# Half of five experts' bias sums moved from TensorE to ScalarE and GpSimd

## The edit

For the first five experts TensorE makes only inner tiles 4 to 7 of the bias. Tiles 0 to 3 are multiplied by ScalarE (each partition of `w2` by its own entry of `b1`, times 32, as the later product with 1/32 sums all partitions), and GpSimd adds the four products into one, and that one to `b12p`. The two new helpers run in iterations 2, 3, 5, 6 and 7: ScalarE's between the tanh and the copy of the transposed output, GpSimd's behind `kept_rows`. The reload of a ring slot also waits for ScalarE's products. In iterations 1 to 7 the units are dealt 6, 4, 2 (twice 6, 2, 4) in place of 4, 6, 2 (twice 4, 4, 4).

```diff
-UNITS = [(0, 0, 0), (4, 6, 2), (4, 6, 2), (4, 4, 4), (4, 6, 2), (4, 6, 2), (4, 6, 2), (4, 4, 4), (4, 8, 4), (8, 4, 16)]
+UNITS = [(0, 0, 0), (6, 4, 2), (6, 4, 2), (6, 2, 4), (6, 4, 2), (6, 4, 2), (6, 4, 2), (6, 2, 4), (4, 8, 4), (8, 4, 16)]
...
+        half = arena[:, 4096:4096 + 4 * D].rearrange("p (t d) -> p t d", d=D)
+        half2 = arena[:, 4096 + 4 * D:4096 + 6 * D].rearrange("p (t d) -> p t d", d=D)
...
# SyncE, load_w(e)
+                if e - 2 < E - 3:
+                    sp.wait_ge(s_bh, e - 1)
...
# GpSimd
+            def b12_half(e):
+                pool.wait_ge(s_bh, e + 1)
+                if e:
+                    pool.wait_ge(s_bq, e)
+                pool.tensor_tensor(half2[:, :, :], half[:, 0:2, :], half[:, 2:4, :], ALU.add).then_inc(s_bs, 1)
+                pool.wait_ge(s_bs, 2 * e + 1)
+                pool.tensor_tensor(half2[:, 0, :], half2[:, 0, :], half2[:, 1, :], ALU.add).then_inc(s_bs, 1)
+                pool.wait_ge(s_bs, 2 * e + 2)
+                pool.wait_ge(s_b12, e + 1)
+                pool.tensor_tensor(b12p[:, e, :], b12p[:, e, :], half2[:, 0, :], ALU.add).then_inc(s_bq, 1)
...
                     kept_rows(k)
+                if 2 <= k < NJ and halved < min((sum(sum(u) for u in UNITS[:k]) + sum(UNITS[k][:2])) // 16, E - 3):
+                    b12_half(halved)
+                    halved += 1
...
# ScalarE
+            def b12_half_products(e):
+                act.wait_ge(s_w[e % 2], wl(e))
+                if e == 0:
+                    act.wait_ge(s_b1, 16)
+                    act.activation(b1p[:, :, :], b1c[:, 0:FT // 2, :], ACT.Copy, scale=32.0).then_inc(s_b1p, 1)
+                    act.wait_ge(s_b1p, 1)
+                else:
+                    act.wait_ge(s_bs, 2 * e)
+                for t in range(FT // 2):
+                    last = act.activation(half[:, t, :], ring[:, e % 2, 1, t, :], ACT.Copy, scale=b1p[:, t, e:e + 1])
+                last.then_inc(s_bh, 1)
...
                     tanh(k - 1)
                 w12_copies(k, 1)
+                if 2 <= k < NJ and halved < min((sum(sum(u) for u in UNITS[:k]) + sum(UNITS[k][:2])) // 16, E - 3):
+                    b12_half_products(halved)
+                    halved += 1
                 if 1 <= k <= NJ:
                     oT_copy(k - 1)
...
# TensorE, b12_sums(e)
-                for t in range(FT):
+                t0 = FT // 2 if e < E - 3 else 0
+                for t in range(t0, FT):
                     g = t % 4
-                    last = pe.matmul(b[32 * g:32 * (g + 1), :], b1c[:, t, e:e + 1].broadcast_to([P, 32]), ring[:, e % 2, 1, t, :], start=(t < 4), stop=(t >= 4),
+                    last = pe.matmul(b[32 * g:32 * (g + 1), :], b1c[:, t, e:e + 1].broadcast_to([P, 32]), ring[:, e % 2, 1, t, :], start=(t < t0 + 4), stop=(t >= 4),
                                      tile_position=(0, 32 * g))
...
# TensorE, bias(0)
-                    pe.wait_ge(s_b12, 5)
+                    pe.wait_ge(s_bq, 5)
```

More of the change, by code:

```diff
@@ L63, in block_kernel @@
         b12p = sb("b12p", [P, E, D])
-        b1c = sb("b1c", [P, FT, E])
+        b1c, b1p = sb("b1c", [P, FT, E]), sb("b1p", [P, FT // 2, E])
         wx_sb, wc = sb("wx_sb", [P, 2, D]), sb("wc", [P, 2, D])
@@ L157, in block_kernel @@
         s_third, s_warm = sem("third_tuple_ready"), sem("warm_ready")
+        s_b1p, s_bh, s_bs, s_bq = sem("b1p_ready"), sem("b12_half_products"), sem("b12_half_step"), sem("b12_half_added")
         s_zd, s_scat = sem("dispatch_zeroed"), sem("scattered")
@@ L328, in _ @@
             pool.memset(disp_i[:, T - 2:T, TOK], NTOK).then_inc(s_zero, 1)
+            def b12_half(e):
[8 more added lines that the diff above has]
+                pool.tensor_tensor(b12p[:, e, :], b12p[:, e, :], half2[:, 0, :], ALU.add).then_inc(s_bq, 1)
+            halved = 0
             for k in range(NJ + 3):
```

## The computation

```python
h = jnp.einsum('ecd,edf->ecf', disp, w1) + b1[:, None, :]
y = jnp.einsum('ecf,efd->ecd', h, w2) + b2[:, None, :]
# folded: y = disp @ (w1 @ w2) + (b1 @ w2 + b2), for every expert
```

## Where the time went without the edit

| | before |
|---|---|
| median of 3 runs | 211.97 us (211.38 to 212.06) |
| profiled execution | 212.31 us, span 210.6 us |
| PE busy | 191.2 us (91%) |
| DVE busy | 151.8 us (72%) |
| POOL busy | 111.0 us (53%) |
| ACT busy | 67.6 us (32%) |

### One profiled run, no edit

How to read it: one execution, slowest core, us unless ns; L and a number is a source line. 1 busy time by engine, 2 the same in 40 slices (tenths; PEclk the granted TensorE clock), 3 DMA queues, 4 the chain that set the end, 5 groups by cost and what they waited for, 6 DMA issues and landing times.

```text
span 210.6 us, 3301 instructions
## 1 busy us (share of the span) xinstructions
PE 191.2 (91%) x1026; PEld 145.4 (69%) x1026; DVE 151.8 (72%) x504; ACT 67.6 (32%) x179; POOL 111.0 (53%) x153
## 2 busy tenths in 40 slices
PE   6999999999999999999999999889999979999500
PEld 2768788687777877867786786676787767778300
DVE  0547265988798798899979879979748204699970
ACT  2123212341523241442143245123231162566440
POOL 2345135313757565578277547557462750467673
PEclk9999999999999999999999999999999999999975
DMA  6999999983714824002292185290375189712211
GB/s 187 284 366 429 293 378 418 395 301 92 311 40 107 325 84 150 3 0 100 50 353 100 50 277 195 103 364 37 124 227 228 49 256 360 284 37 92 81 36 52
DMA packets 12153, 40.10 MB, mean 190 GB/s; under 512 B 1901, under 2 KB 5249, under 8 KB 10824
## 3 DMA queue, kind: packets, MB, share of 16 engines
q1 hardware_dynamic: 9520, 34.41, 46.0%
q0 software_dynamic: 2096, 5.05, 6.6%
q10 hardware_dynamic: 520, 0.44, 0.7%
HBM read 28.62 MB, written 12.62 MB: 196 GB/s over the span
## 4 chain that ended last, share of the span: by engine, by line
issue 27%; POOL 24%; PE 23%; DVE 12%; DMA 8%; ACT 2%; POOLq 1%; SPq 0%; DVEq 0%
DMA slot_rows<-disp,slot 5%; PE psW L936 4%; POOL zw L295 4%; POOL hb L269 3%; PE psTB L850 3%; POOL x_sb L299 3%; POOL slot_rows L314 3%; POOL disp L263 3%; POOL rstd_b L259 2%; POOL rstd_y L259 2%; DMA wx_sb<-in_wx 2%; PE psKV L906 2%; DMA arena<-slot_rows 2%; POOL nmb L290 1%; DVE stats_z L774 1%
## 5 line engine op out<-in xcount | busy, mean ns | idle before, releaser
L936 PE MATMUL psW<-ring 128*128 128x256 f32 x256 | 60.3, 381 | 0.0
L936 PEld LDWEIGHTS psW<-ring 128*128 128x128 f32 x256 | 47.6, 190 | 6.7 <-issue 0.9
L314 POOL DMA_INDIRECT slot_rows<-disp,slot x16 | 16.2, 1015 | 12.7 <-issue 5.1
L384 POOL DMA_INDIRECT out_x<-disp,arena x16 | 16.5, 1029 | 6.9 <-issue 5.7
L263 POOL TENSOR_TENSOR disp<-xres,rows 128x512 f32<-128x512 f32 x8 | 10.3, 1286 | 16.6 <-DVE o_sb L597 16.6
L850 PE MATMUL psTB<-arena,wc 128*128 128x256 f32 x64 | 15.6, 386 | 1.2 <-DVE xres L559 1.2
L913 PE MATMUL psP<-wo_sb,oT 128*128 128x264 f32 x64 | 16.0, 393 | 0.0
L906 PE MATMUL psKV<-win_sb,hd 128*128 128x512 f32 x32 | 15.1, 593 | 0.0
L913 PEld LDWEIGHTS psP<-wo_sb,oT 128*128 128x128 f32 x64 | 11.7, 190 | 3.2 <-issue 1.3
L850 PEld LDWEIGHTS psTB<-arena,wc 128*128 128x128 f32 x64 | 11.6, 190 | 3.2 <-issue 1.9
L404 ACT ACTIVATE x1T<-psTB 128x512 f32<-128x512 f32 x8 | 4.8, 597 | 27.2 <-PE psTB L850 27.2
(11 more groups left out here) (172 smaller groups left out, 421.7 us busy)
## 6 DMA issues: line engine op xcount, KB each, us to landing
ring<-in_w12in SPq DMA_DIRECT2D x8, 2048.0 KB, 9.0
slot_rows<-disp SPq DMA_DIRECT2D x8, 514.0 KB, 7.5
arena<-slot_rows SPq DMA_DIRECT2D x7, 514.0 KB, 7.6
out_x<-x_sb SPq DMA_DIRECT2D x8, 256.0 KB, 4.0
arena<-in_x_fm SPq DMA_DIRECT2D x1, 1024.0 KB, 9.3
x_sb<-in_x_tok SPq DMA_DIRECT2D x1, 1024.0 KB, 11.4
win_sb<-in_win SPq DMA_DIRECT2D x1, 640.0 KB, 7.1
rows<-in_rows SPq DMA_DIRECT2D x1, 640.0 KB, 8.3
```

Of the source, the lines that this page charges most:

```text
L314: pool.indirect_dma_start(out=xdisp, out_offset=bass.IndirectOffsetOnAxis(ap=slot[:, l, j:j + 1], axis=0), in_=disp[:, l * NJ + j, :], in_ ...
L384: pool.indirect_dma_start(out=out_rows, out_offset=bass.IndirectOffsetOnAxis(ap=slots_i[:, e, s, TOK:TOK + 1], axis=0), in_=zo[:, c:c + D] ...
L936: mm = pe.matmul(AC[:, c * D:(c + 1) * D], ring[:, e % 2, 0, t, c * P:(c + 1) * P], ring[:, e % 2, 1, t, :], start=(t == 0), stop=(t == 7))
```

## A guess before measuring

It took a loop through both VectorE and TensorE to bound the eight-block stage. Three blocks gaining about 0.3 us and two nothing made 0.9 us off 211.97 us: 211.1 us, range 209.4 to 213.3.

## Measured

Run time went up by 4.8%.

The changed kernel takes 222.06 us (median of 4 runs, 221.17 to 223.92) beside 212.01 us for the kernel before on the same chip: a ratio of 1.0485, with a 95% interval of 1.0426 to 1.0544. It is 10 us slower. The profiled execution took 223.92 us, with a span of 222.2 us.

A forecast was written before the change was run, and what follows sets the result against it.

The forecast's parts named there:

- The bias product stands on the path, so about 0.5 us leaves it five times.: Eight-block stage, between attention output and its transposes: halving five bias products of 1.07 us saves 2.5 us at most.
- The loop: Eight-block stage: claimed to run through both VectorE and TensorE, via transposes and output projection; VectorE waits 1.05 us for the projection.
- GpSimd's additions hold up VectorE, h comes about 0.9 us late, and the wait for the projection takes most of it; 0.3 us of each 0.5 us is lost.: At VectorE's 0.73 us h normalization: new GpSimd additions delay h about 0.9 us, mostly absorbed by the 1.05 us projection wait.
- The slower case that I named: GpSimd's additions alternate with h normalization's halves: h 1.5 us late, five blocks lose about 0.4 us each, 213.9 us; slower 0.30.
- The six units in the first gap make two experts' sums end inside it; that takes those two blocks' gain and little more.: TensorE's first gap, blocks 2 and 6: next unit waits for ScalarE's 0.60 us bank copy, costing those blocks' gain.
- ScalarE's four products fit before its next copy.: ScalarE's queue: four products of about 0.54 us each were claimed to fit before its next copy.

## Afterwards

### Why the prediction was wrong

The prediction was 211.1 us, a small gain; the change takes 222.06 us beside 212.01 us. Two parts of it each cost some 5 us and nothing is gained against them. The new deal of units (two more in the first gap of an iteration, two fewer in the second) alone, on the kernel before, took 218.31 us beside 212.84 us: 5.5 us. GpSimd's additions are the other: with them cut to 2 columns and nothing else changed, the kernel took 216.57 us in place of 222.06 us (1.0204 and 1.0485 of the kernel before on their chips); with the old deal, 212.69 in place of 216.88 us.

*The bias product stands on the path, so about 0.5 us leaves it five times.* This step failed, and the whole gain rested on it. The product did become shorter, 0.64 us for 1.07, and the projection and VectorE's `r_sb` came 0.36 us earlier. But with both costs taken out (old deal, additions of 2 columns) the kernel took 212.69 us beside 212.84: no gain. VectorE's next operation under a GpSimd addition, `hd`, grew from 0.77 to 1.12 us and ended at the same 108.35 us. The loop was closed through VectorE and GpSimd (output, routing, h, `stats_b`, GpSimd's `rstd_b` and `hb`, then `hd`), and VectorE's idle time of 1.05 us ahead of the projection's result did not show that TensorE set the pace: in the iteration followed, an earlier end of that wait only lengthened the next hold. Nor did the product stand there five times: in iteration 7 of the kernel before, the output's transposes waited 0.70 us for VectorE's output, and in the changed kernel they did so in all five (0.22 to 1.72 us), the halved product being done by then.

*GpSimd's additions hold up VectorE, h comes about 0.9 us late, and the wait for the projection takes most of it; 0.3 us of each 0.5 us is lost.* The mechanism was right, the size was not. (The sum also slipped: 0.3 lost of 0.5 leaves 0.2 us a block, and it counted 0.3.) I counted the h normalization alone. Ahead of it stands `slot`, on two columns, which lay under the first addition and took 1.18 us instead of 0.16; h took 1.49 instead of 0.73 us, so h was done 1.8 us later; and later `rg`, under a GpSimd addition (`zw`) that now runs later, took 1.53 instead of 0.91 us. Each of the five intervals with additions became 0.9 to 1.4 us longer, where I had expected to keep a gain of 0.2 to 0.3 us. The slower case that I named, 213.9 us, had the right mechanism with the same omission.

For `slot` and `rg` the rule is in the Trainium skill, page "SBUF — State Buffer", section "Who interferes with whom": a VectorE operation with two inputs in SBUF contends with a GpSimd operation that reads SBUF. The trace agrees: `slot`, with two such inputs, ended 0.02 us after GpSimd's addition, while the bias addition, with one of its inputs in PSUM, took 0.39 to 0.42 us in all eight cases, and 0.42 us where, put ahead of the routing, it started in the middle of a GpSimd addition of 1.28 us. Two inputs are not the only case that these rows show: `over` (1.02 us) and h (1.49 us), with one tensor input each, were held too.

*The six units in the first gap make two experts' sums end inside it; that takes those two blocks' gain and little more.* This step failed too. TensorE's wait for the bank's copy came where I said, twice, 0.78 us each, but it does not make the price of 5.5 us. I did not follow the product behind the gap, the next block's first one, to its reader: ScalarE applies the relu to it, and that relu stands ahead of the tanh in ScalarE's queue. In the kernel before with the new deal alone, in the iteration where the fourth expert ends in the gap, the tanh's input was ready at 120.72 us and the tanh ran at 122.22 us, behind a relu that started at 121.73 us; VectorE waited 1.73 us for it, 0.49 us before. Where no expert ends in the first gap, the two extra units alone still add 0.2 to 0.3 us, and 0.84 us in the first iteration. With the tanh put ahead of the relu the new deal took 212.8 us beside 212.75, with TensorE's two waits still in the trace. How much of that is a gain of the new order by itself was not separated; the intervals behind the two waits were still 0.8 and 0.6 us longer than before, so the waits are not shown to be free.

*ScalarE's four products fit before its next copy.* This held: they took 1.69 us together (2.16 us estimated), and with them, their semaphores and the old deal in place but short additions the kernel kept its time.

### What to carry to other kernels

Before work is given to GpSimd, list every VectorE operation that will lie under it, the two-column ones too: here a two-column operation under a long addition lasted to the end of that addition, and idle time elsewhere did not absorb all of it. Before work is moved within an in-order queue, follow each delayed result to its reader and look at what stands behind that reader in its own queue. A wait for an engine does not prove that this engine sets the pace; cutting the other costs away in one run (here the old deal and additions of 2 columns, 212.69 beside 212.84 us) shows what the saving is worth by itself.

### What the runs showed of the hardware that was not expected

Not expected was how exactly a GpSimd addition's end sets that of the operation under it: `hd`, with 256 columns, ended 0.28 us after it whether it had started 0.35 us earlier or not, and `slot`, with two columns, ended 0.02 us after it. And ScalarE's products of 128x256 with a scale per partition took 0.50 us each, and as they overlap, four took 1.69 us together; those with scale and bias took 0.59 us each, and two of them 1.08 us together.
